# A four-layer graph network: the last layer's bias by one-row products on TensorE, and the copy on ScalarE

### What is the reference?

```python
# layer 3 (L2_gnn), attention with 4 heads of 32 features
h_prime = (x @ weight.T).reshape(n, heads, f_out)
C = alpha_src[None, :, :] + alpha_dst[:, None, :]
tau = adj_t * jnp.exp(jnp.maximum(0.2 * C, C))
tau_sum = jnp.sum(tau, axis=1, keepdims=True)
z = jnp.einsum('mnh,nhf->mhf', adj_t * (tau / tau_sum), h_prime)
x = _layernorm(x + z.reshape(n, heads * f_out) + bias)
# layer 4 (L3_gnn), distance
h = z @ W + B                       # B is the bias of the change, one row of 128; z is x of above
mask = (dist_matrix < CUTOFF) & ~jnp.eye(N, dtype=bool)
S = jnp.where(mask, jnp.exp(-(1.0 / r - 1.0 / mu[0]) ** 2 / (2.0 * sigma[0] ** 2)), 0.0)
x = _layernorm(x + S @ h)
```

### Which lines change?

The bias row enters the accumulation of the product with `W` as a first product with one row: a column of ones times the bias row. ScalarE copies the finished bank to `xt` after tile 20; VectorE has no part in it any more.

```diff
             def l2_project(c):
                 pe.wait_ge(l2_xt, c + 1)
                 for t in range(TPC):
-                    last = mm(bank[6][:, t * P:(t + 1) * P], stageT[:, t * P:(t + 1) * P], wp[:, W3N:W3N + F],
-                              start=True, stop=True)
+                    q = slice(t * P, (t + 1) * P)
+                    mm(bank[6][:, q], ones[0:1, :], rp[0:1, R_B3:R_B3 + F], start=True, stop=False)
+                    last = mm(bank[6][:, q], stageT[:, q], wp[:, W3N:W3N + F], start=False, stop=True)
                 last.then_inc(l2_h_ps, 1)
...
+            def l2_keep_h(c):                                   # ScalarE
+                act.wait_ge(l2_h_ps, c + 1)
+                fn(xt[:, chunk(c)], bank[6], ACT.Copy).then_inc(l2_h, 1)
...
+                    if tail and nt == 20:
+                        l2_keep_h(c - 1)
...
             sense(1)
+            l2_keep_h(NCH - 1)
             l3_chunk(0, begin=2)
...
-            def l2_keep_h(c):                                   # VectorE
-                dve.wait_ge(l2_h_ps, c + 1)
-                v.tensor_tensor(tiles(xt[:, chunk(c)]), tiles(bank[6]),
-                                bc[:, R_B3:R_B3 + F].unsqueeze(1).broadcast_to([P, TPC, F]), ALU.add)\
-                    .then_inc(l2_h, 1)
...
-                    if tail and nt == 23:
-                        l2_keep_h(c - 1)
...
             refine(2)
-            l2_keep_h(NCH - 1)
             cut(4)
```

### What does the profiler show before the change?

One profiled execution on the slowest core, in us unless ns is written; L12 is line 12 of the kernel. 1 busy time (PEld: TensorE's weight loads), 2 busy tenths in 40 slices (PEclk: granted clock), 3 DMA queues, 4 the chain that ended last, 5 costly groups with the idle time before them and its releaser, 6 DMA issues.

```text
span 1572.6 us, 23682 instructions
## 1 busy us (share of the span) xinstructions
PE 1507.9 (96%) x8582; PEld 597.3 (38%) x8582; DVE 1404.3 (89%) x2028; ACT 1035.6 (66%) x1294; POOL 851.6 (54%) x303
## 2 busy tenths in 40 slices
PE   8999999899999979999999999999999999899997
PEld 3444454344444432333333333333333333444443
DVE  4677678899999989999999999999999999799894
ACT  2343435999999985555565555556555556988883
POOL 2444433011111119999999999999999995000000
PEclk9999999999999989999999999999999999999999
DMA  9878888898888842432232233223232225688871
GB/s 360 336 286 317 327 298 319 316 342 323 317 325 320 320 187 83 135 109 104 85 131 85 108 108 108 102 86 128 88 108 108 81 103 219 265 303 304 306 298 47
DMA packets 48858, 326.11 MB, mean 207 GB/s; under 512 B 5249, under 2 KB 5378, under 8 KB 10626
## 3 DMA queue, kind: packets, MB, share of 16 engines
q1 hardware_dynamic: 42576, 281.23, 48.9%
q10 hardware_dynamic: 6194, 43.61, 7.0%
HBM read 280.71 MB, written 44.11 MB: 207 GB/s over the span
## 4 chain that ended last, share of the span: by engine, by line
PE 68%; DVE 14%; ACT 12%; issue 4%; DMA 1%; POOL 0%; ACTq 0%; DVEq 0%; SPq 0%
PE ps L723 15%; PE ps L482 15%; PE ps L686 12%; PE ps L671 12%; PE ps L766 5%; ACT work L896 3%; DVE work L1620 2%; DVE ring L1619 2%; ACT work L890 1%; DMA ring<-in_adjT_dram 1%; DVE work L1410 1%; ACT work L900 1%; PE ps L673 1%; DVE work L1411 1%; PE ps L703 1%
## 5 line engine op out<-in xcount | busy, mean ns | idle before, releaser
L445 POOL TENSOR_TENSOR work<-work,ring 128x1024 f32<-128x1024 f32 (+1 forms) x256 | 708.4, 2812 | 47.9 <-DVE work L1533 35.0
L1533 DVE SCALAR_TENSOR_TENSOR work<-ps,wn,ring 128x512 f32<-128x512 f32 x1024 | 678.6, 743 | 13.6 <-ACT ps L1034 9.8
L723 PE MATMUL ps<-work,gat 128*32 128x512 f32 x1216 | 295.4, 592 | 0.0
L686 PE MATMUL ps<-work,gat 128*32 128x512 f32 x512 | 262.6, 594 | 9.9 <-ACT work L1090 7.3
L671 PE MATMUL ps<-work,en 128*1 128x512 f32 x1024 | 266.0, 595 | 1.1 <-DVE work L1533 1.1
L672 PE MATMUL ps<-work,wd_h 128*2 128x512 f32 x512 | 263.2, 596 | 0.0
L673 PE MATMUL ps<-work,wd_m 128*3 128x512 f32 x512 | 263.2, 596 | 0.0
L703 PE MATMUL ps<-ring,wd_a 128*3 128x512 f32 x512 | 262.4, 594 | 0.0
L723 PE MATMUL ps<-work,wp 128*32 128x512 f32 x512 | 261.3, 592 | 0.0
L482 PE MATMUL ps<-ring,xa 128*128 128x512 f32 x512 | 227.3, 600 | 5.7 <-DMA ring<-in_adjT_dram 5.7
L766 PE MATMUL ps<-work,xt 128*128 128x512 f32 x512 | 227.1, 601 | 5.7 <-ACT work L1147 4.5
(11 more groups left out here) (250 smaller groups left out, 2879.4 us busy)
## 6 DMA issues: line engine op xcount, KB each, us to landing
ring<-in_adjT_dram SPq DMA_DIRECT2D x152, 1024.0 KB, 6.9
ring<-in_adj_dram SPq DMA_DIRECT2D x64, 1024.0 KB, 4.8
s_kept<-work ACTq DMA_DIRECT2D x40, 1024.0 KB, 7.9
work<-s_kept SPq DMA_DIRECT2D x40, 1024.0 KB, 4.9
vnext<-v_rows SPq DMA_DIRECT2D x7, 1024.0 KB, 9.3
out_dram<-stage SPq DMA_DIRECT2D x8, 256.0 KB, 5.5
xt<-in_x_T_dram ACTq DMA_DIRECT2D x1, 1536.0 KB, 7.3
xa<-in_x_nat_dram SPq DMA_DIRECT2D x1, 1024.0 KB, 12.9
```

Source lines behind the costliest of these rows:

```text
L445: nc.gpsimd.tensor_tensor(tau2[:, nt % NTAU, 0:k, :], tau[:, nt % NTAU, 0:k, :], a.unsqueeze(1).broadcast_to([P, k, CH]), ALU.mult).then_i ...
L686: mm(bank[7][0:FO, :], g_m, tau2[:, slot, MASKED, :], **flags)
L723: last = mm(bank[4][h * FO:(h + 1) * FO, :], g, tau2[:, slot, h, :], **flags)
L1533: v.scalar_tensor_tensor(out=tau[:, nt % NTAU, h, :], in0=bank[h], scalar=wn[:, nt, h:h + 1], in1=a, op1=ALU.mult, op0=ALU.is_lt if h == M ...
```

### What were the times without the change?

| | |
|---|---|
| time, median of 3 runs | 1576.23 us (1576.14 to 1576.51) |
| profiled execution, own time / span | 1574.39 / 1572.6 us |
| mean granted TensorE clock | 0.986 |
| TensorE busy | 1507.9 us, 96% |
| VectorE busy | 1404.3 us, 89% |
| ScalarE busy | 1035.6 us, 66% |
| GpSimd busy | 851.6 us, 54% |
| chain that ended last | PE 68%, DVE 14%, ACT 12%, issue 4% |

### What happened to the run time?

The edit cost 1.5% of the run time.

The changed kernel takes 1599.64 us (median of 4 runs, 1595.74 to 1606.07), the kernel before 1576.18 us (median of 4, 1574.83 to 1576.51). The ratio is 1.015, 95% interval 1.0134 to 1.0167: 1.5% slower, well over the forecast of 1585.0 us and outside its range. The four runs of the changed kernel spread over 10.3 us, those of before over 1.7 us; in a later series of 14 runs the kernel before spread over 5.4 us.

The account below looks back on a forecast made before the run. TensorE was taken to set the pace in the first seven chunks, ScalarE at the distance layer's start. 7.6 us for seven chunks plus 1.2 us for the eighth gave 8.8 us, so 1585.0 us, range 1580.0 to 1588.5 us.

Parts of the forecast that it names:

- the price of the block: Attention layer, product with `W`: four more products cost the 1.09 us of the existing four, 7 x 1.09 = 7.6 us.
- The statement on the columns: TensorE's one-row products have as many columns and weight columns as the existing four, so the same 1.09 us together.
- a smaller relief: On TensorE, possible if the one-row products overlap with their neighbours; no size or chance of its own given.
- TensorE sets the pace: First seven chunks: waits run through TensorE's matmuls, 91.79 us apart; its 0.89 us border wait is for ScalarE, VectorE second.
- The rival that VectorE was the pace: Seven chunks each give back 0.68 us, 4.8 us in all, kernel 1571.5 us; faster by over 0.2% had chance 0.04.
- the copy costs nothing in the chunks: ScalarE's copy of about 0.58 us should cost nothing: a third of its time is free, result needed much later.
- The start of the distance layer: Eighth chunk, ScalarE's chain: copy adds 0.58 us and may wait for products ending about a microsecond later; 1.2 us for both.

### Why was the prediction wrong?

**The measured cause.** The kernel became 1.5% slower (1576.18 to 1599.64 us) because the change alternates one-row products with products of 128 rows on TensorE, the engine that sets the pace. Each of the seven changes per block costs about 0.195 us: with the same eight products per chunk and one, four and seven changes between the two kinds, a chunk took 92.87, 93.44 and 94.03 us, against 92.68 us with eight products of 128 rows and 91.79 us before. Of the 2.24 us that a chunk became longer at full clock, 0.89 us are the four products more and 1.35 us the seven changes. And at the end of the block, which then lasts 3.33 us, TensorE's granted clock fell to half in some chunks, which cost another 1.6 us in each of them.

**The step that failed: the price of the block.** The prediction said that a one-row product has as many columns and as many weight columns as a full one, takes the same time, and that four more of them add 1.09 us to a chunk. They added 2.24 us at full clock. From the first block to the end of the attention layer the kernel before took 587.2 us and the changed one 607.7 us, 20.5 us more, where the sum had 7 x 1.09 = 7.6 us. The 1.09 us was the whole block of four products, and that ends with about 0.2 us until products of another shape begin; products of one kind follow each other after 0.22 us. Four more products with 128 rows added 0.89 us. The statement on the columns was right: the one-row products put together, with a single change, made a chunk 1.08 us longer. That this is close to the 1.09 us of the prediction is chance: it is 0.89 us for the products and 0.19 us for a change that the prediction did not know of. It expected the neighbours to give time back, if anything ("a smaller relief", should the one-row products overlap with them); they took more. The loads of the weights are alike too, 0.182 us for one row and 0.189 us for 128 rows in the rows of the changed kernel (minimum, median and maximum in ns; L658 is the one-row product, L659 the product with `W`):

```profile
L658 PEld LDWEIGHTS ps<-rp,ones x64: 181/182/184, 735.7 to 1369.3; 1*128 1x128 f32 x64
L659 PEld LDWEIGHTS ps<-wp,stageT x64: 186/189/333, 736.1 to 1369.7; 128*128 128x128 f32 x64
```

What was left out is what happens between products of two kinds. One product in place of the other is cheap, one next to the other is not. The Trainium skill, page "TensorEngine Tiling (Array Packing)", section "Tiling Modes", lists tiles of 32 rows by 128 columns as a mode beside the full 128 by 128 and says that changing the mode drains the engine. The page does not say that a product with one row runs in that mode, and no run shows it; if it does, the traces agree with the page and put the price at 0.195 us a change here. What the traces show is that the next weight load comes late: in a block with four changes, the loads begin 0.21 to 0.22 us apart where the kind stays and 0.41 to 0.43 us apart where it changes, and only within a kind does a load start ahead of its product. That this is a drain, and not something else that happens at a change, no run shows.

**The clock was not in the sum at all.** In the profile of the changed kernel the granted clock fell to the lower of its two levels (1.2 GHz) at the end of the first three of the seven blocks in the attention layer, and those chunks took 95.6 us and not 94.0. In a kernel that has the one-row products as well, but leaves the copy on VectorE, it fell at the end of all seven. It fell at none with a block of 2.75 us (four changes), of 2.17 us (one change), of 1.99 us (all products with 128 rows) or of 1.09 us (before). So the fall comes with the longest block, ten times of fourteen; what decides it in a given chunk, and whether it is the length of the block or what is in it, stays open. The falls may explain a part of the spread of the changed kernel: its four runs had mean clocks of 0.985, 0.985, 0.982 and 0.977 at 1595.74, 1596.96, 1602.33 and 1606.07 us, and seven falls are worth 7 x 1.6 = 11 us. How large a part is not shown, since only the fastest of the four has a trace, and the kernel with the bias by products of 128 rows, whose trace has no such fall, spread by 7.2 us as well (1581.91 us at a mean clock of 0.988 to 1589.13 us at 0.981). The Trainium skill, page "TensorE: Matmul & The Clock Gate", section "HAM oscillation — how this bites in real kernels", tells of falls that come from idle gaps. Here the profile shows TensorE busy for 3.00 us of 3.00 ahead of the fall. No idle gap of the page's kind is to be seen in the records, and the busy share does not warn of the fall; but the ends of products are modelled there, so that short gaps between them would not show.

**The account of the profiled executions.** 7 blocks x 0.89 us for the four more products are 6.2 us; 7 x 7 changes x 0.195 us are 9.6 us; 3 falls of the clock x 1.6 us are 4.8 us. From the end of the attention layer to the end of the kernel it takes 1.9 us more (below), and the first block comes 0.9 us earlier (735.65 against 736.56 us). Together 21.6 us; the spans differ by 1594.0 - 1572.6 = 21.4 us. The profiled execution is the fastest of the four runs. The other 2 us, up to the medians' difference of 23.5 us, have no trace.

**What held: TensorE sets the pace.** The prediction judged that a lighter VectorE gives nothing back, since TensorE's only visible wait at a chunk's border, 0.89 us, is for ScalarE. With the copy alone moved to ScalarE, 0.68 us per chunk taken off VectorE and TensorE's work as before, the kernel took 1576.16 us against 1575.92 (ratio 0.999 to 1.0012), and the chunk stayed at 91.79 us. The rival that VectorE was the pace and 4.8 us would come back is refuted by that run. In the changed kernel the wait of 0.89 us is still there.

**What held: the copy costs nothing in the chunks.** The same run shows it. The prediction's reason was that ScalarE is idle a third of the time and that the result is needed late. In the stretch that it named ScalarE is busy 64.34 us of 113, so it is idle 43% of the time; the reason is the stronger for it.

**The start of the distance layer: right in kind.** The prediction put down 1.2 us for the last chunk, since ScalarE leads there and the copy may wait for the products. The chain's last row of the attention layer ends at 1323.79 us before and at 1343.33 us after, as the two rows show, the first from the kernel before,

```profile
1322.06 1.73 PE ps L723 x12
```

the second from the changed kernel:

```profile
1341.60 1.73 PE ps L724 x12
```

From there to the end it takes 1572.6 - 1323.79 = 248.8 us before and 1594.0 - 1343.33 = 250.7 us after, 1.9 us more; the copy waits 2.02 us for the longer block. With the copy alone moved the same stretch took 249.2 us, so the copy itself is worth 0.4 us and the rest comes with the longer block. Mis-sized by 0.7 us, this is not where the forecast was lost.

### What carries over to other kernels?

A small product that differs in its number of rows from its neighbours on TensorE is priced by how often the kind changes and not by its columns alone: here 0.195 us for each change and 0.22 us for a product. Where such products are needed on an engine that sets the pace, put those of one kind together (1583.5 us against 1599.6 us for the same products, though the kernel before took 1576.3 us), and compare with leaving the work where it was: an addition that VectorE makes during a copy it has to make anyway, on an engine off the chain, cost nothing here. A stretch of small products on TensorE is to be checked for the granted clock of the microseconds behind it, even if the engine counts as busy.

### What did the hardware show that was not expected?

- A change between a product with one row and one with 128 rows costs about 0.195 us, linear in the number of changes within 0.02 us per chunk (0, 1, 4 and 7 changes: 92.68, 92.87, 93.44 and 94.03 us). In the rows of the products of the block with four changes the loss is blurred: they start 0.32 us apart (829.29, 829.61, 829.93). The rows of the weight loads show each one: the next loads begin 0.21 to 0.22 us later where the kind stays and 0.41 to 0.43 us later where it changes.
- TensorE's granted clock fell to half at the end of a block of 3.33 us in which the records show the engine busy all the time: at three of seven such blocks in one kernel and at all seven in the other, and at none of the blocks of 2.75, 2.17, 1.99 and 1.09 us. Each fall cost 1.6 us.
